# An 8-core stack of four cross-attention layers: packing of the first layer's keys, the gram products, and pieces of GpSimd's subtractions

### What does this kernel compute?

```python
q = heads(x @ W_q)
k_t, v_t = heads(text_ehs @ W_k), heads(text_ehs @ W_v)
probs_t = softmax(einsum('bhsd,bhtd->bhst', q, k_t) * Dh ** -0.5)
text_out = einsum('bhst,bhtd->bhsd', probs_t, v_t)
...
qsem = l2norm(einsum('bhst,bte->bhse', probs_t, text_ehs))  # layer 3 only
sem = einsum('bhse,bne->bhsn', qsem, l2norm(ip_ehs))
probs_ip = softmax(q @ k_ip * Dh ** -0.5 + 0.5 * sem) * spatial_mask
out = (text_out + probs_ip @ v_ip) @ W_out + b_out + x
```

### Which lines change?

The first layer's keys go into their packed form by twelve transfers from GpSimd's queue instead of twenty selection matmuls and ten copies; the packed buffers are cleared at the start, one by VectorE and one by GpSimd, and the segment rows are written by two transfers. The selection matrices for the queries and the rounded identity are made by ScalarE instead of VectorE. The gram matrix is held in full in its high part, with a low part, doubled off the diagonal, for the blocks on and right of the diagonal. The probabilities enter only as their high part, halved; the other factor is the full probability less that half. So a block takes one or two matmuls instead of three; the columns left of the diagonal are now computed too. The last group takes three result banks at once, and its norms are summed by TensorE. GpSimd's subtractions that make low parts of weights and of the context are made in four instructions each. The scheduler's own offsets are changed with this.

```diff
@@ make_plan @@
-            add("POOL", "wl", s, 0, us_pool(NCK * C), [("wh", s, 0)])
+            add("POOL", "wl", s, 0, NCK * us_pool(C), [("wh", s, 0)])
...
-        for u in range(PAIRS if l == 0 else 0):
-            add("PE", "ks", l, u, us_half(TE, 2), [("kl", l, 1 if u < 8 else 2)] + (
-                [("kcp", l, u - 2)] if u > 1 else [("qc", l, GROUPS - 1 - u), ("qd", l, GROUPS - 1 - u)]))
-            engine, us = ("ACT", 0.19 + us_act(TE)) if u % 2 else ("DVE", us_dve(TE))
-            add(engine, "kcp", l, u, us, [("ks", l, u)], chain="kcp" + engine)
         for h in range(H):
-            u, _ = pair_of(h)
             add("PE", "s", l, h, us_half(MAIN[l]),
-                [("qc", l, h // GH), ("qd", l, h // GH), ("kcp", 0, u) if l == 0 else ("kp", l, 5 if h < 16 else 8),
+                [("qc", l, h // GH), ("qd", l, h // GH), ("kp" if l else "kq", l, 5 if h < 16 else 8),
...
@@ buffers @@
-        PARTS_ = sb("parts", [128, max(4 * NCK * C, 4 * NT * GH * SQ)], F32R)
+        PARTS_ = sb("parts", [128, 4 * NCK * C], F32R)
         WS = PARTS_[:, 0:4 * NCK * C].rearrange("p (s n k c) -> p s n k c", s=2, n=2, k=NCK)
-        PTS = PARTS_[:, 0:4 * NT * GH * SQ].rearrange("p (s n i q) -> p s n i q", s=2, n=2, i=NT)
+        PTS = PARTS_[:, 0:2 * NT * GH * SQ].rearrange("p (s i q) -> p s i q", s=2, i=NT)
...
-        SPARE = KP[1][:, :, :].rearrange("p h t -> p (h t)")
-        SELK8 = SPARE[:, 0:8 * XROWS].rearrange("p (n h r) -> p n h r", n=2, h=GH)
-        SELK4 = SPARE[:, 8 * XROWS:12 * XROWS].rearrange("p (n h r) -> p n h r", n=2, h=2)
...
-        GM = sb("gram", [128, 2, GRAM_W], F32R)
-        FREE_W = W[:, 0:3, :, :].rearrange("p s k c -> p (s k c)")
-        ZT = [FREE_W[:, k * NT * GH * SQ:(k + 1) * NT * GH * SQ].rearrange("p (i q) -> p i q", i=NT) for k in range(2)]
+        GM, GL = sb("gram", [128, NT, TE], F32R), sb("gram_low", [128, GRAM_W], F32R)
+        FREE_W = W[:, 0:5, :, :].rearrange("p s k c -> p (s k c)")
+        ZT, P2 = [[FREE_W[:, k * NT * GH * SQ:(k + 1) * NT * GH * SQ].rearrange("p (i q) -> p i q", i=NT) for k in ks]
+                  for ks in ((0, 1), (2, 3))]
...
@@ helpers @@
-        def probs_low(engine, e, k):
+        def probs_double(engine, e, k):
+
 
             g, i, r = k // NT, k % NT, rows_of(3, k % NT)
             engine.wait_ge(p_high, k + 1)
-            e.tensor_tensor(PTS[0:r, g % 2, 1, i, :], PT[(GROUPS * 3 + g) % 4][0:r, i, :], PTS[0:r, g % 2, 0, i, :],
-                            ALU.subtract).then_inc(p_low[g in LOW_ON_DVE], 1)
+            if g > 1:
+                engine.wait_ge(z_ready, k - 2 * NT + 1)
+            e.tensor_tensor(P2[g % 2][0:r, i, :], PT[(GROUPS * 3 + g) % 4][0:r, i, :], PTS[0:r, g % 2, i, :],
+                            ALU.subtract).then_inc(p_double[g in DOUBLE_ON_DVE], 1)
...
+        def packed_rows(l, i, r, half):
+
+            rows = slice(HALF_AT * half + MROWS + r, HALF_AT * half + HROWS, len(KPARTS))
+            if i == 1:
+                return KP[l % 2][rows, 0:8, :].bitcast(F32), KC[half:128:2, KPARTS[r], 0:2, :].bitcast(F32)
+            return KP[l % 2][rows, 8:PAIRS, :].bitcast(F32), KC[64 + half:128:2, KPARTS[r], 2, :].bitcast(F32)
+
+        def select_matrix(cast, sel, parts, n, p0):
 
             p1 = p0 + D * n
             for r, part in enumerate(parts):
                 for half in range(2):
                     rows = slice(HALF_AT * half + MROWS + r, HALF_AT * half + HROWS, len(parts))
-                    last = e.tensor_copy(sel[p0:p1, part, :, rows],
-                                         IDN[p0:p1, p0:p1].rearrange("p (c g b) -> p b g c", b=2, g=n // 2)[:, half, :, :])
+                    last = cast(sel[p0:p1, part, :, rows],
+                                IDN[p0:p1, p0:p1].rearrange("p (c g b) -> p b g c", b=2, g=n // 2)[:, half, :, :])
             return last
...
@@ TensorE @@
-                                right = CTS[:, b, k, 128 * i:TE] if kind == "G" else WS[:, s % 2, b, k, :]
+                                right = CTS[:, b, k, :] if kind == "G" else WS[:, s % 2, b, k, :]
...
-            def select_keys(u):
-
-                g, t = u // 2, u % 2
-                pe.wait_ge(k_low, 2 if g < 4 else 3)
-                if u == 0:
-                    pe.wait_ge(k_select_ready, 1)
-                if u > 1:
-                    pe.wait_ge(k_copied[u % 2], u // 2)
-                else:
-                    wait_queries(pe, 0, GROUPS - 1 - u)
-                dst = ST[0:XROWS, u % 2, :]
-                if g < 4:
-                    for part in range(2):
-                        last = mm(dst[:, 0:TE], SELK8[:, part, g, :], KC[:, part, t, :], start=(part == 0), stop=(part == 1))
-                else:
-                    for part in range(2):
-                        last = mm(dst[:, 0:TE], SELK4[:, part, t, :], KC[:, part, 2, :], start=(part == 0), stop=(part == 1))
-                last.then_inc(k_selected, 1)
-
             def scores(l, h):
                 u, half = pair_of(h)
-                if l == 0:
-                    pe.wait_ge(k_copied[u % 2], u // 2 + 1)
+                if l == 0 and h == 0:
+                    pe.wait_ge(k_first[0], 96)
+                    pe.wait_ge(seg_first, 32)
+                elif l == 0 and h == 16:
+                    pe.wait_ge(k_first[1], 96)
...
+            def gram_block(dst, g, i, j, start, stop):
+
+
+                r, rj = rows_of(3, i), rows_of(3, j)
+                last = mm(dst[0:r, 0:GH * SQ], GM[0:rj, j, 128 * i:128 * i + r], PTS[0:rj, g % 2, j, :], start=start, stop=(stop and j > i))
+                if j <= i:
+                    at = GRAM[j] + 128 * (i - j)
+                    last = mm(dst[0:r, 0:GH * SQ], GL[0:rj, at:at + r], PTS[0:rj, g % 2, j, :], start=False, stop=stop)
+                return last
+
             def gram(k):
 
-                g, i = k // NT, k % NT
-                on_dve = g in LOW_ON_DVE
-                pe.wait_ge(p_low[on_dve], NT * nth_alike(LOW_ON_DVE, g) - NT + i + 1)
-                if k > 1:
-                    pe.wait_ge(z_ready, k - 1)
-                else:
+
+                g, n = k // NT, k % NT
+                if k == 0:
                     pe.wait_ge(kv_used, len(PIECES))
                     pe.wait_ge(g_low, NT)
-                r = rows_of(3, i)
-                for j in range(i + 1):
-                    rj = rows_of(3, j)
-                    at = GRAM[j] + 128 * (i - j)
-                    for n, (a, b) in enumerate(PARTS):
-                        last = mm(KVB[0:r, k % 2, 0:GH * SQ], GM[0:rj, a, at:at + r], PTS[0:rj, g % 2, b, j, :],
-                                  start=(j == 0 and n == 0), stop=(j == i and n == 2))
-                last.then_inc(gp_ready, 1)
-
-            def norms(g):
-                pe.wait_ge(z_summed[g in SUM_ON_DVE], nth_alike(SUM_ON_DVE, g))
-
-                so_far = ORDER["PE"][:ORDER["PE"].index(("N", 3, g))]
+                    pe.wait_ge(g_step, NT - 1)
+                if g < GROUPS - 1:
+                    pe.wait_ge(p_high, NT * g + NT)
+                    if k > 1:
+                        pe.wait_ge(z_ready, k - 1)
+                    for j in range(NT):
+                        last = gram_block(gram_bank(k), g, n, j, j == 0, j == NT - 1)
+                    last.then_inc(gp_ready, 1)
+                else:
+                    pe.wait_ge(p_high, k + 1)
+                    if n == 0:
+                        pe.wait_ge(z_ready, NT * g)
+                        wait_maxima(pe, 3, g)
+                    for i in range(NT):
+                        last = gram_block(gram_bank(NT * g + i), g, i, n, n == 0, n == NT - 1)
+                        if n == NT - 1:
+                            last.then_inc(gp_ready, 1)
+
+            def norms(n):
+
+
+                g, i = min(n, GROUPS - 1), n - GROUPS + 1
+                if i < 0:
+                    pe.wait_ge(z_summed[g in SUM_ON_DVE], nth_alike(SUM_ON_DVE, g))
+                else:
+                    pe.wait_ge(z_ready, NT * g + i + 1)
+                so_far = ORDER["PE"][:ORDER["PE"].index(("N", 3, n))]
                 pe.wait_ge(raw_copied, sum(kind == "pv" for kind, _, _ in so_far))
+                r = rows_of(3, max(i, 0))
                 for j in range(GH):
                     n = N_COL + GH * g + j
-                    last = mm(OT[0:SQ, n:n + 1], ZT[g % 2][:, 0, j * SQ:(j + 1) * SQ], ONES[:, 0:1], start=True, stop=True)
-                last.then_inc(norm_ready, 1)
+                    last = mm(OT[0:SQ, n:n + 1], ZT[g % 2][0:r, max(i, 0), j * SQ:(j + 1) * SQ], ONES[0:r, 0:1],
+                              start=(i < 0 or i == 0 and j == 0), stop=(i < 0 or i == NT - 1 and j == GH - 1))
+                if i < 0 or i == NT - 1:
+                    last.then_inc(norm_ready, 1)
...
@@ ScalarE @@
+            act.wait_ge(const_in, 16)
+            act.wait_ge(select_zeros, 1)
+            select_matrix(copy, SEL8, QPARTS, 8, 0)
```

(119 more changed lines are left out.)

83 lines of the change are left out of this document (29 added, 54 removed), and 15 rows, old and new, of the table AHEAD.

### What did one profiled run look like?

How to read it: one execution, slowest core, us unless ns; L and a number is a source line. 1 busy time by engine, 2 the same in 40 slices (tenths; PEclk the granted TensorE clock), 3 DMA queues, 4 the chain that set the end, 5 groups by cost and what they waited for, 6 DMA issues and landing times.

```text
span 198.7 us, 4539 instructions; the slowest of 8 cores (193.6 to 198.7 us)
## 1 busy us (share of the span) xinstructions
PE 185.4 (93%) x1656; PEld 160.5 (81%) x1656; DVE 128.4 (65%) x337; ACT 107.6 (54%) x259; POOL 70.3 (35%) x98
## 2 busy tenths in 40 slices
PE   7797999999799999996999999999999999899983
PEld 7585868867798986794899999999898789799772
DVE  6595436959986616779671389766228867538961
ACT  2004607668881056895634688763148777676040
POOL 8993001515483000492001414033000679790000
PEclk9999589999999999999999999999999999999965
DMA  6899995059904966860382630480030000000001
GB/s 165 233 319 338 291 340 182 0 141 299 354 8 104 193 195 151 284 244 0 81 156 69 170 122 0 112 162 23 7 79 16 0 3 2 0 2 3 0 3 29
DMA packets 12338, 24.25 MB, mean 122 GB/s; under 512 B 2480, under 2 KB 4892, under 8 KB 12316
## 3 DMA queue, kind: packets, MB, share of 16 engines
q1 hardware_dynamic: 12156, 23.93, 42.1%
q0 software_dynamic: 160, 0.02, 0.2%
HBM read 19.41 MB, written 0.14 MB: 98 GB/s over the span
## 4 chain that ended last, share of the span: by engine, by line
PE 70%; DVE 21%; DMA 3%; issue 2%; POOL 1%; ACT 1%; SPq 1%; DVEq 0%; POOLq 0%
PE pieces L886 15%; PE scores L997 8%; PE pieces L1138 7%; PE scores_t L1045 6%; PE pieces L901 5%; PE o_acc L1068 4%; PE misc L942 3%; DMA constants<-in_constants 3%; PE pieces L890 3%; DVE ident_r L1397 3%; PE pieces L895 2%; PE pieces L906 2%; DVE neg_max L1444 2%; DVE sums L1472 2%; PE scores_t L956 2%
## 5 line engine op out<-in xcount | busy, mean ns | idle before, releaser
L1444 DVE TENSOR_REDUCE neg_max<-scores 112x1 fp32r<-112x77 f32 (+2 forms) x120 | 43.9, 409 | 18.6 <-PE scores L997 17.3
L1297 ACT ACTIVATE probs<-scores_t 128x448 f32<-128x448 f32 (+3 forms) x60 | 30.9, 535 | 8.7 <-PE scores_t L1045 8.5
L997 PE MATMUL scores<-k_packed,q_packed 114*112 114x368 f32 (+2 forms) x80 | 29.1, 378 | 3.6 <-DVE neg_max L1444 3.5
L1722 POOL TENSOR_TENSOR parts<-weights,parts 128x1280 fp32r<-128x1280 f32 x6 | 17.6, 2932 | 18.8 <-ACT parts L1206 18.8
L1045 PE MATMUL scores_t<-q_packed,k_packed 114*128 114x224 f32 (+3 forms) x120 | 22.5, 286 | 0.2 <-ACT q_packed L1206 0.2
L886 PE MATMUL pieces<-parts,ctx_parts 128*128 128x320 f32 (+4 forms) x120 | 21.7, 316 | 0.0
L1138 PE MATMUL pieces<-parts,gram 128*128 128x448 f32 (+2 forms) x90 | 21.0, 373 | 0.7 <-DVE weights L1567 0.7
L997 PEld LDWEIGHTS scores<-k_packed,q_packed 114*112 114x112 f32 x80 | 13.7, 176 | 8.9 <-issue 4.7
L1045 PEld LDWEIGHTS scores_t<-q_packed,k_packed 114*128 114x128 f32 (+3 forms) x120 | 18.7, 186 | 2.4 <-issue 1.1
L680 POOL TENSOR_TENSOR parts<-probs,parts 128x448 fp32r<-128x448 f32 (+1 forms) x12 | 13.6, 1155 | 19.4 <-ACT parts L1206 19.3
L886 PEld LDWEIGHTS pieces<-parts,ctx_parts 128*128 128x128 f32 (+4 forms) x120 | 17.8, 181 | 0.2 <-issue 0.2
(11 more groups left out here) (188 smaller groups left out, 349.1 us busy)
## 6 DMA issues: line engine op xcount, KB each, us to landing
k_packed<-k_parts SPq DMA_DIRECT2D x18, 188.0 KB, 4.4
weights<-in_L_k SPq DMA_DIRECT2D x8, 320.0 KB, 5.8
weights<-in_L_v SPq DMA_DIRECT2D x8, 320.0 KB, 6.4
weights<-in_S_k SPq DMA_DIRECT2D x8, 320.0 KB, 8.7
weights<-in_S_v SPq DMA_DIRECT2D x8, 320.0 KB, 6.4
wq<-in_L_q SPq DMA_DIRECT2D x4, 480.0 KB, 6.2
ctx<-in_ctx SPq DMA_DIRECT2D x4, 375.0 KB, 9.9
weights<-in_L_kip SPq DMA_DIRECT2D x4, 320.0 KB, 4.4
```

Source lines behind the costliest of these rows:

```text
L997: mm(SB_[0:SQ, h % 2, 0:n], QP[0:XROWS, u, half, :], KP[l % 2][0:XROWS, u, 0:n], start=True, stop=True).then_inc(s_ready, 1)
L1297: nc.scalar.activation(PT[G % 4][0:r, c, :], ST[0:r, n % 2, 0:GH * SQ], ACT.Exp, scale=SCALE).then_inc(exp_done, 1)
L1444: last = v.tensor_reduce(MX[:, h // GH, h % 2, h % GH // 2, s:s + 1], SB_[0:SQ, h % 2, t0:t1], AX.X, ALU.max, negate=True)
L1722: g_.tensor_tensor(WS[:, l % 2, 1, :, :], W[:, SLOT[SPLIT[l]], :, :], WS[:, l % 2, 0, :, :], ALU.subtract).then_inc(w_low, 1)
```

### How long did it take before?

| what | us |
|---|---|
| three runs | 200.62, 213.06, 215.99 |
| profiled execution, device time | 200.6 |
| its span, slowest core (6) | 198.7 |
| spans of all cores | 193.6 to 198.7 |
| TensorE matmul busy | 185.4 (93%) |
| VectorE busy | 128.4 (65%) |
| ScalarE busy | 107.6 (54%) |
| GpSimd busy | 70.3 (35%) |

### Did it help?

New time over old: 1.080, so slower.

The kernel after takes 214.7, 215.7 and 216.4 us, against 200.0 to 200.6 us of the kernel before: the ratio is 1.080, with a 95% interval of 1.073 to 1.087. The profiled execution took 214.7 us, with core spans of 207.5 to 212.9 us. I had predicted 194 us.

A forecast was written before the change was run, and what follows sets the result against it. TensorE, busy 93% of the span, was taken to bound the kernel. 200.6 - 5.4 (TensorE work) - 2.4 (start) - 2 (subtractions, end) + 3 (transfers) = 193.8, rounded to 194 us; 188 to 201 in 8 of 10 cases.

The forecast's parts named there:

- Against this stand twelve transfers: First layer's keys: twelve transfers issued by GpSimd while weights load; values' matmuls should cover them, crowded VectorE maxima cost 3 us.
- this way of going wrong: First scores: keys land 8 us late in loaded queues, TensorE waits, clock falls, 203 us; slower by over 2%: 0.09.
- The selections' 3.4 us: First layer, TensorE: ten selections of keys, two matmuls each, at 0.34 us in the chain, are removed: 3.4 us less.
- the start's 2.4 us: Start: casts on ScalarE end near 12.5 us, before the queries need them: about 1.4 us, perhaps 1 us of clock.
- The gram products' 2.0 us net: TensorE: gram products fall from 90 matmuls to 75, saving 3.5 us; gram pieces over all columns add 1.5 us.
- GpSimd's subtractions in four pieces: VectorE's small_exp, 2.83 us, read as waiting out GpSimd's 2.93 us subtraction; four pieces shorten the wait: 1 us.
- The end: End of the kernel: the sums over products, 0.63 us each, leave the chain: 1 us gained.

### Why was the prediction wrong?

**The main cause.** About 13 of the 15 us come from packing the first layer's keys by transfers. It puts 1.44 MB more (six transfers of 188 KB and six of 47 KB) on the 16 DMA engines while these are full of weight loads (share 1.00 to 1.02 from 12 to 34 us), and TensorE then waits 13.5 us for the keys, from 25.7 to 39.2 us. With TensorE's packing, the old start and the first layers' old order put back, and the rest of the change kept, the kernel took 201.8 and 203.0 us instead of 214.7. When the loads behind were held until the keys had landed, the first scores began at 29.3 instead of 39.1 us; but then TensorE waited for what had been held (10.8 us on ScalarE, which stood still for the load of the second context, or, with that context loaded first, 7.0 us on weights beside 5.5 us on keys: 215.2 us in all). So holding the loads back won nothing in the two places tried. Before, the packing cost TensorE 3.4 us; after, it costs the 16 DMA engines, which the first layer's loads need too, some 6 us of their time (3.0% of the span on GpSimd's queue, 0.2% before), in a stretch in which they had none to give.

**GpSimd's queue alone doesn't explain the wait.** GpSimd's issues stood still for 5.7, 4.8 and 9.4 us, the first two ahead of keys that the first scores need, which looked like the cause. With the small loads moved out of their way the needed keys were issued by 25.2 instead of 30.0 us, and the first scores began only 1.5 us earlier (213.2 to 213.7 us in all). With the keys issued by ScalarE, from 20.5 us on in the slowest core, they took 10.3 us to land instead of 8.9 and the first scores began at 36.9 us; on the other seven cores they began at 33.1 to 34.7 us, against 38.4 to 40.0 us after. The Trainium skill, "DMA: Bandwidth & Descriptors", section "Issuing engines are not separate DMA queues", says that transfers started by the sync, scalar or GpSimd engine all run on the same 16 DMA engines and interleave. The traces agree: from 24 to 34 us after, the loads' queue held 70.3% of the 16 engines and GpSimd's 28.7%. The run with ScalarE's queue took 207.4 us in its one execution, 7 us less than after. In it TensorE waited 6.7 us for queries that ScalarE had yet to copy, and did sixteen of the values' products behind that wait while the keys landed, so 0.5 us of waiting for keys was left. How much of the 7 us comes from the earlier issue and how much from this order of TensorE's work was not tried apart; nor was an order that keeps the values' products for that time by design.

**"Against this stand twelve transfers ... the values' matmuls should cover them ... I put 3 us on this"** is the step that failed. I took the cost of the transfers for TensorE's lost overlap alone, and read the DMA share of 1.01 in 12 to 24 us as a background, not as a full resource to which 1.44 MB was added. The values' matmuls did not cover the landing: the wait is 13.5 us where I had put 3 us. Most of these matmuls were done before it; when TensorE ran out of work, only 10 of the 32 were left, behind the first scores, about 2.7 us at the 0.27 us that one takes at full clock. Behind the wait TensorE ran at a granted clock of 0.50, its lower level of 1.2 GHz, until about 45 us, and a pair of those matmuls took 1.07 us instead of 0.54. I had named this way of going wrong, late landing in loaded queues and a fallen clock, but at 8 us and 203 us in all, and gave everything slower by over 2% a chance of 0.09.

**The selections' 3.4 us and the start's 2.4 us**, which I had expected to gain by taking the ten selections of keys off TensorE and the casts off VectorE, show in the trace. Up to the second layer's queries TensorE is busy 60.0 instead of 63.0 us even with its slow stretch; the casts on ScalarE ended at 10.6 us; TensorE had 0.49 instead of 1.46 us without work in 12 to 24 us, at full clock instead of 0.82, so about 1.0 of the 1.4 us of work-free time went. They were swallowed on the slowest core: 3.0 us less work and 12.5 us more without work are the 9.5 us by which the first stage grew.

**The gram products' 2.0 us net** (3.5 saved by 75 matmuls instead of 90, 1.5 added by wider pieces of the gram matrix) did not come. The wider pieces cost 1.6 us (7.6 against 6.0 us, summed over the shapes), near the estimate. But on the slowest core the stage of the last layer is 58.1 us with the gram part and its order alone on the kernel before, against 54.9, and 59.6 after. There the granted clock fell in the middle of the stage. The windows around the first fall, after, on core 2:

```profile
164.00:166.00 2.00, 1.45 (x10) 0.81 (x8) 1.74 (x5) 1.86 (x5) 0.83 (x1) 1.00 0.03 8
166.00:168.00 2.00, 1.41 (x4) 0.71 (x5) 1.71 (x5) 1.93 (x5) 1.69 (x3) 1.00 0.00 0
168.00:170.00 2.00, 2.00 (x9) 1.76 (x9) 1.04 (x2) 0.35 (x1) 0.90 (x1) 0.56 0.00 0
```

TensorE had 1.1 us without work in 4 us (before, 0.5 us in the matching stretch, and no fall), as five first-pass scores in a row went at VectorE's pace of 0.54 us each and a product now needs the whole group's high parts. That alone does not explain the fall: core 4 of the same execution had 1.42 and 1.45 us of work in the same two windows and kept a clock of 1.00 from there to 188 us. What tips it stays open. What it costs is shown: after, the stage took 55.0 to 55.1 us on the three cores with a clock of 0.95, and 58.1 to 59.9 us on the five with 0.85 to 0.90. Even on the three, products with fewer matmuls were worth nothing: before, the stage took 54.2 to 55.1 us. Whole kernels put this part at about 1.6 us (201.0 and 201.6 against a median of 199.7) to 2.4 us (1.2% in the run that had the subtractions in four as well, with an interval that reaches from none to 5 us). How it divides between the new arithmetic and the new order was not tried.

**GpSimd's subtractions in four pieces (1 us expected)** did shorten a wait of VectorE: the step small_exp, which took 2.83 us in the first layer, takes 0.48 us at most. But small_scores still took 2.77 us in the second, and the two middle stages are as long as before (37.97 and 36.97 us against 37.78 and 37.07). With TensorE's packing kept and the new gram products in, the kernel took 201.8 and 203.0 us with the pieces and 201.0 and 201.6 us without: no gain. Yet in the profiled execution of each the last layer began at 138.2 us with them and at 139.6 us without, in the median of the cores. So about 1 us may have been won there and lost again in the last stage, where the clock fell on more cores; one execution of each doesn't settle it.

**The end (1 us expected, from sums over products leaving the chain)** wasn't won: from the start of the last products with the values to the end it is 14.3 us after and 12.7 us before.

### What carries over to other kernels?

Before you move work from a compute engine to transfers, read the share of the DMA engines in that very stretch, and price the transfer by its landing time there (8.9 us here), not by its bytes. With that share at 1.0, an earlier issue won 1.5 us here, another engine's queue 7 us, and holding the loads back nothing, as TensorE then waited for what was held. And look at every core before you explain a stage by the slowest one: here the same stage took 55 us on some cores and 58 to 60 us on others, with the clock.

### What did the runs show of the hardware that I had not expected?

- Copies from one on-chip buffer to another fill the DMA engines at about half the loads' rate when they are almost alone there: 160 GB/s at a share of 1.05, against 312 GB/s at 1.02. Beside the loads they cost less. Issued by ScalarE, the same 1.44 MB held the 16 engines for 2.9% of 205.6 us, 6.0 us, beside the loads, and for 3.9% of 215.9 us, 8.4 us, with the loads held. In the kernel after, GpSimd's queue held them for 3.0% of 212.9 us, 6.4 us, for 1.53 MB. Whether the copies' layout or their crowding each other makes the difference was not tried. The Trainium skill, "DMA: Bandwidth & Descriptors", section "Anatomy of one DMA — SWDGE (gpsimd) path", fits a transfer as 2.0 us plus its bytes at 436 GB/s; by that a transfer of 188 KB would land in 2.4 us, an estimate. Here one took 8.9 us in the median beside the loads, and 3.9 to 5.2 us (medians of the cores) with the loads held.
- An engine's issue of transfers can stand still although no semaphore is waited for: GpSimd's for 5.7, 4.8 and 9.4 us, ending within about 1 us of the landing of earlier transfers of its own. ScalarE's issues, too, ran on for 3.7 and 4.2 us (four and six transfers), and the copies behind them in its stream came late. With the loads held they still took 2.6 and 4.4 us, so the full engines account for little of it, and TensorE still waited 5.7 us for a copy behind them (6.7 us beside the loads).
- The same program can lose the full clock on some cores of one execution and keep it on others: in the last layer, 48.6 us of TensorE's work at 0.95 on core 4 became 53.2 us at 0.85 on core 2.
